# The last pair's x goes through its table ahead of the shared weight, in the periods of pairs 58 and 59

### What does this kernel compute?

```python
# x (128, 64, 1024) f32, itok (128,) in 0..15, cond_w (16, 64, 64) f32
# w_q (1024, 1024) int8, scale (1024,) f16, bias (1024,) f16
W = cond_w[itok]                              # one 64x64 table per batch
y = einsum('bct,bcd->bdt', x, W)              # product with the table
w = w_q.astype(float16) * scale[None, :]
out = x + (einsum('bsi,io->bso', y, w) + bias)
```

### What does the change do?

The pair `LAST` (63) is computed the other way round. Its x is loaded as it lies into `end_x` at the start. In the periods of pairs 56 and 57 ScalarE and VectorE split a batch of it each into a high and a low part. In the periods of pairs 58 and 59 TensorE multiplies a batch each by its table (`end_third`, two matmuls of 512 columns), behind the first four blocks of the pair's first half, into the `g_ps` tiles of the other parity; ScalarE and VectorE add up its parts in `end_y`. In the SyncE periods 59 and 60, 16 transfers within SBUF bring it into the quarters layout `xq`, and from there it goes through transposition, split and the weight product like each other pair. VectorE then adds `end_x` plus bias to the weight product. One of the three last stores is issued by ScalarE's queue. The last two rounds of four pairs stand outside the loop, where before it was one.

```diff
     GROUPS = [0, 2, 1, 3]
     LAST = PAIRS - 1
     END_PIECES = [slice(0, NH), slice(NH, NH + NH // 2), slice(NH + NH // 2, O)]
+    FIRST_SPLIT = LAST - 7
+    FIRST_THIRD = FIRST_SPLIT + 2
     EARLY = 5
     KH = KT // 2
...
         both = [sb(f"both{s}", [P, O], fp32) for s in range(TWO)]
         res = [sb(f"res{s}", [P, O], fp32) for s in range(SLOTS)]
-        end_w = [sb(f"end_w_{n}", [P, P], fp32r) for n in ("hi", "lo")]
-        end_g = [sb(f"end_g_{n}", [P, O], fp32r) for n in ("hi", "lo")]
+        end_x = sb("end_x", [P, T], fp32)
+        end_g = [sb(f"end_g{b}", [P, T], fp32r) for b in range(BP)]
+        end_w = [sb(f"end_w{b}", [P, 2 * D], fp32r) for b in range(BP)]
+        end_y = sb("end_y", [P, T], fp32)
         g_ps = [[pb(f"g_ps{s}_{h}", [P, NH], fp32) for h in range(HALVES)] for s in range(TWO)]
         o_ps = [pb(f"o_ps{b}", [P, O], fp32) for b in range(BP)]
-        end_ps = g_ps[(LAST - 1) % TWO]
         s_cond = sem("cond_loaded")
         s_table = sem("table_loaded")
...
                     period(r * SLOTS + s, s, r)
             one(0)
-            with eng.Fori(1, ROUNDS - 1) as r:
+            with eng.Fori(1, ROUNDS - 2) as r:
                 one(r)
+            one(ROUNDS - 2)
             one(ROUNDS - 1)
             for s in range(extra):
                 period(PAIRS + s, s, ROUNDS)
...
             load_x(0, 0)
             def period(pair, s, r):
-                if exists(pair + SLOTS):
+                if exists(pair + SLOTS) and not (isinstance(pair, int) and pair + SLOTS == LAST):
                     sp.wait_ge(s_xt, pair + 1)
                     load_quarters(pair + SLOTS, s)
-                if exists(pair + 1):
+                if isinstance(pair, int) and FIRST_THIRD < pair <= FIRST_THIRD + BP:
+                    b = pair - FIRST_THIRD - 1
+                    sp.wait_ge(s_xt, LAST - SLOTS + 1)
+                    sp.wait_ge(s_end_y, b + 1)
+                    for q in range(b * NQ // BP, (b + 1) * NQ // BP):
+                        for g in GROUPS:
+                            sp.dma_start(xq[LAST % SLOTS][g * Q:(g + 1) * Q, q, :],
+                                         end_y[q * Q:(q + 1) * Q, g * TQ:(g + 1) * TQ]).then_inc(s_end_xq, DMA)
+                if exists(pair + 1) and not (isinstance(pair, int) and pair + 1 == LAST):
                     t = (s + 1) % SLOTS
                     at_least(sp, s_out[t], DMA * (r + (s + 1) // SLOTS))
                     load_x(pair + 1, t)
...
                                          ).then_inc(s_last_out, DMA)
                     else:
                         for n, c in enumerate(END_PIECES):
-                            sp.wait_ge(s_end_res, n + 1)
-                            sp.dma_start(out_pairs[LAST, :, c], res[LAST % SLOTS][:, c]).then_inc(s_last_out, DMA)
+                            if n != 1:
+                                sp.wait_ge(s_end_res, n + 1)
+                                sp.dma_start(out_pairs[LAST, :, c], end_x[:, c]).then_inc(s_last_out, DMA)
                 elif exists(pair - 2):
                     t = (s - 2) % SLOTS
                     sp.wait_ge(s_res, pair - 1)
                     sp.dma_start(pair_of(out_pairs, pair - 2), res[t][:, :]).then_inc(s_out[t], DMA)
+            sp.dma_start(end_x[:, :], x_pairs[LAST, :, :]).then_inc(s_end_x, DMA)
             rounds(sp, period, 2)
             for s in range(SLOTS):
                 sp.wait_ge(s_out[s], DMA * (ROUNDS - (s >= (LAST - 1) % SLOTS)))
...
                 if exists(pair + 1):
                     pool.wait_ge(s_g, HALVES * pair)
                     take_low(pair + 1, (s + 1) % TWO)
-                if exists(pair):
+                if isinstance(pair, int) and pair == LAST:
+                    pool.wait_ge(s_end_lo, BP)
+                    nc.gpsimd.tensor_tensor(end_x[:, :], end_x[:, :], bias_bc[:, :], ALU.add).then_inc(s_end_xb, 1)
+                elif exists(pair):
                     add_bias(s, r)
             rounds(pool, period, 2)
...
             take_down(1)
             g_high(2, 0, 1)
-            def end_high(h):
-                act.wait_ge(s_g, HALVES * LAST + h + 1)
-                nc.scalar.activation(end_g[0][:, cols(h)], g_ps[LAST % TWO][h][:, :], ACT.Copy).then_inc(s_end_hi, 1)
-            def end_pick():
-                act.wait_ge(s_end_zero, 2)
-                for b in range(BP):
-                    c = act.value_load(cond_sb[0:1, LAST * BP + b:LAST * BP + b + 1], min_val=0, max_val=S - 1)
-                    for n in range(2):
-                        nc.scalar.activation(end_w[n][rows(b), rows(b)],
-                                             parts[rows(b), bass.ds(c, 1), n * D:(n + 1) * D].bitcast(fp32)
-                                             .rearrange("p a d -> p (a d)"), ACT.Copy).then_inc(s_end_w, 1)
+            def end_high(b):
+                if b == 0:
+                    act.wait_ge(s_end_x, DMA)
+                nc.scalar.activation(end_g[b][rows(b), :], end_x[rows(b), :], ACT.Copy).then_inc(s_end_hi, 1)
+            def end_pick(b):
+                c = act.value_load(cond_sb[0:1, LAST * BP + b:LAST * BP + b + 1], min_val=0, max_val=S - 1)
+                nc.scalar.activation(end_w[b][:, :],
+                                     parts[:, bass.ds(c, 1), b * D:(b + 2) * D].bitcast(fp32)
+                                     .rearrange("p a d -> p (a d)"), ACT.Copy).then_inc(s_end_w, 1)
+            def end_take_down(b, two):
+                act.wait_ge(s_end_o, b + 1)
+                for h in range(HALVES):
+                    nc.scalar.activation(end_y[rows(b), cols(h)], g_ps[two][h][rows(1 - b), :], ACT.Copy
+                                         ).then_inc(s_end_down, 1)
             def end_turn():
...
                         act.wait_ge(s_both, BP * (LAST - 1))
                         nc.scalar.activation(low[rows(b), cols(h)], o_ps[b][rows(1 - b), cols(h)], ACT.Copy
                                              ).then_inc(s_low, 1)
-                end_high(0)
             def period(pair, s, r):
                 if isinstance(pair, int) and pair >= LAST:
                     if pair == LAST:
                         g_high(LAST - 1, (LAST - 1) % TWO, 1)
-                        end_pick()
                         end_turn()
                     else:
-                        end_high(1)
+                        act.wait_ge(s_end_res, 2)
+                        act.dma_start(out_pairs[LAST, :, END_PIECES[1]], end_x[:, END_PIECES[1]]
+                                      ).then_inc(s_last_out, DMA)
                     return
                 if isinstance(pair, int) and pair < 3:
                     return
...
                 if exists(pair + 1):
                     act.wait_ge(s_g, HALVES * pair)
                     take_high(pair + 1, (s + 1) % TWO)
+                if isinstance(pair, int) and FIRST_SPLIT <= pair < FIRST_THIRD:
+                    end_high(pair - FIRST_SPLIT)
+                    end_pick(pair - FIRST_SPLIT)
+                if isinstance(pair, int) and FIRST_THIRD <= pair < FIRST_THIRD + BP:
+                    end_take_down(pair - FIRST_THIRD, (s + 1) % TWO)
                 if exists(pair):
                     act.wait_ge(s_o, BP * (pair - 1))
                     g_high(pair, s % TWO, 0)
...
             nc.vector.memset(one_row[0:1, :], 1.0).then_inc(s_one, 1)
             def transpose(pair, s, r, two):
-                dve.wait_ge(s_xq[s], DMA * NQ * (r + 1))
+                if isinstance(pair, int) and pair == LAST:
+                    dve.wait_ge(s_end_xq, DMA * NQ * NQ)
+                else:
+                    dve.wait_ge(s_xq[s], DMA * NQ * (r + 1))
                 nc.vector.transpose(xt[two][:, :, :].rearrange("p j (q c) -> p q j c", c=Q),
                                     xq[s][:, :, :].rearrange("p q (j t) -> p q j t", t=Q)).then_inc(s_xt, 1)
...
             add_up(1, 1)
             g_low(2, 0, 1)
-            def end_low(h):
-                dve.wait_ge(s_end_hi, h + 1)
-                nc.vector.tensor_tensor(end_g[1][:, cols(h)], g_ps[LAST % TWO][h][:, :],
-                                        end_g[0][:, cols(h)].bitcast(fp32), ALU.subtract).then_inc(s_end_lo, 1)
+            def end_low(b):
+                dve.wait_ge(s_end_hi, b + 1)
+                nc.vector.tensor_tensor(end_g[b][rows(1 - b), :], end_x[rows(b), :],
+                                        end_g[b][rows(b), :].bitcast(fp32), ALU.subtract).then_inc(s_end_lo, 1)
+            def end_add_up(b, two):
+                for h in range(HALVES):
+                    dve.wait_ge(s_end_down, HALVES * b + h + 1)
+                    done = nc.vector.tensor_tensor(end_y[rows(b), cols(h)], g_ps[two][h][rows(b), :],
+                                                   end_y[rows(b), cols(h)], ALU.add)
+                done.then_inc(s_end_y, 1)
             def end_sum(h, c):
-                end = res[LAST % SLOTS]
```

(59 more changed lines are left out.)

### What did one profiled run look like?

How to read it: one execution, slowest core, us unless ns; L and a number is a source line. 1 busy time by engine, 2 the same in 40 slices (tenths; PEclk the granted TensorE clock), 3 DMA queues, 4 the chain that set the end, 5 groups by cost and what they waited for, 6 DMA issues and landing times.

```text
span 551.4 us, 9465 instructions
## 1 busy us (share of the span) xinstructions
PE 546.7 (99%) x2331; PEld 436.0 (79%) x2331; DVE 422.0 (77%) x464; ACT 391.8 (71%) x591; POOL 439.5 (80%) x202
## 2 busy tenths in 40 slices
PE   9999999999999999999999999999999999999997
PEld 4788888888888888888888888888888888888885
DVE  7888778778777787777787787777777877877865
ACT  5986776767777777767667767777776676676773
POOL 3589787887887887877977878878778779778785
PEclk9999999999999999999999999999999999999999
DMA  8947655655656656557556556566565575575323
GB/s 237 277 136 252 217 175 179 222 165 184 195 181 195 193 181 197 175 167 224 180 167 210 176 185 202 176 193 189 168 214 184 175 203 176 175 215 166 115 114 114
DMA packets 57306, 102.68 MB, mean 186 GB/s; under 512 B 6449, under 2 KB 40498, under 8 KB 57298
## 3 DMA queue, kind: packets, MB, share of 16 engines
q1 hardware_dynamic: 56402, 101.80, 59.7%
q10 hardware_dynamic: 896, 0.79, 0.5%
HBM read 69.01 MB, written 33.55 MB: 186 GB/s over the span
## 4 chain that ended last, share of the span: by engine, by line
PE 99%; DVEq 0%; issue 0%; DVE 0%
PE g_ps L581 86%; PE o_ps L645 11%; PE o_ps L593 1%; PE g_ps L597 1%; PE g_ps L672 0%; PE o_ps L610 0%; DVEq L89 0%; DVE idle L462 0%; DVE res L539 0%; DVEq L538 0%
## 5 line engine op out<-in xcount | busy, mean ns | idle before, releaser
L581 PE MATMUL g_ps<-w,xt_lo 128*128 128x512 f32 x1016 | 402.3, 396 | 0.0
L581 PE MATMUL g_ps<-w,xt_hi 128*128 128x512 f32 x1016 | 401.5, 395 | 0.0
L342 ACT ACTIVATE gg<-g_ps 64x512 fp32r<-64x512 f32 x252 | 149.5, 593 | 122.4 <-PE g_ps L581 119.1
L581 PEld LDWEIGHTS g_ps<-w,xt_lo 128*128 128x128 f32 x1016 | 191.3, 188 | 46.2
L581 PEld LDWEIGHTS g_ps<-w,xt_hi 128*128 128x128 f32 x1016 | 190.5, 188 | 46.0 <-issue 0.6
L263 POOL TENSOR_TENSOR res<-res,both 128x1024 f32<-128x1024 f32 x62 | 149.7, 2415 | 87.2 <-DVE both L499 87.2
L477 DVE TENSOR_TENSOR gg<-g_ps,gg 64x512 fp32r<-64x512 f32 x252 | 173.6, 689 | 48.3 <-ACT gg L342 42.3
L499 DVE TENSOR_TENSOR both<-o_ps,low 64x1024 f32<-64x1024 f32 x124 | 151.6, 1222 | 68.3 <-ACT low L365 66.4
L257 POOL TENSOR_TENSOR xt_lo<-xt,xt_hi 128x1024 fp32r<-128x1024 f32 x62 | 149.3, 2409 | 9.4 <-ACT xt_hi L329 9.4
L267 POOL TENSOR_TENSOR res<-res,bias_bc 128x1024 f32<-128x1024 f32 x64 | 137.8, 2154 | 0.0
L365 ACT ACTIVATE low<-o_ps 64x1024 f32<-64x1024 f32 x124 | 125.7, 1014 | 3.1 <-PE o_ps L645 1.6
(11 more groups left out here) (39 smaller groups left out, 35.7 us busy)
## 6 DMA issues: line engine op xcount, KB each, us to landing
res<-in_x_dram SPq DMA_DIRECT2D x64, 512.0 KB, 4.3
xq<-in_x_dram SPq DMA_DIRECT2D x252, 128.0 KB, 3.2
out_dram<-res SPq DMA_DIRECT2D x62, 512.0 KB, 3.0
out_dram<-res SPq DMA_DIRECT2D x3, 256.0 KB, 2.0
xq<-in_x_dram ACTq DMA_DIRECT2D x4, 128.0 KB, 3.7
wq_words<-in_L_ffn_w_q_dram SPq DMA_DIRECT2D x4, 128.0 KB, 4.4
table<-in_L_cond_weights_dram SPq DMA_DIRECT2D x2, 256.0 KB, 5.4
wq_words<-in_L_ffn_w_q_dram ACTq DMA_DIRECT2D x4, 64.0 KB, 3.0
```

The costliest lines, as they stand in the source:

```text
L342: nc.scalar.activation(gg[two][b][rows(b), cols(h)], g_ps[two][h][rows(b), :], ACT.Copy).then_inc(s_ghi, 1)
L581: last = nc.tensor.matmul(g_ps[two][h][:, :], part[two][:, k, :], w[:, k, cols(h)], start=(k == 0 and part is xt_hi), stop=(k == KT - 1 an ...
```

### How long did it take before?

| | us |
|---|---|
| time, median of 3 | 554.07 |
| profiled execution, its own time | 553.26 |
| its span | 551.4 |
| TensorE (PE) busy | 546.7 (99%) |
| VectorE (DVE) busy | 422.0 (77%) |
| ScalarE (ACT) busy | 391.8 (71%) |
| GpSimd (POOL) busy | 439.5 (80%) |
| chain of waits, TensorE's share | 99% |
| chain of waits, L581 / L645 | 86% / 11% |

### What was predicted before the run?

TensorE was taken to bound the kernel, at the end too. The terms -2.15 (end matmuls), -0.05 (stores), +0.93 (new matmuls) and +1.65 (stalls) sum to +0.4 us: 554.4 us, between 553.0 and 555.6.

### Did it help?

The edit cost 0.87% of the run time.

| | before | changed |
|---|---|---|
| time, median us | 553.98 (553.33 to 555.14, 6 runs) | 558.92 (557.52 to 559.99, 6 runs) |
| ratio, 95% interval | | 1.0087 [1.0068, 1.0106] |
| profiled execution, its time / span | 553.26 / 551.4 | 557.52 / 555.5 |

What follows compares the result with a forecast made beforehand.

Steps and rivals of the forecast that it cites:

- The eight matmuls at the end are worth 2.15 us: Kernel end: the eight L672 matmuls go, so TensorE's last matmul ends at 545.88, not 548.03: 2.15 us less.
- Four matmuls come in for 0.93 us: Periods 58 and 59: two new TensorE matmuls in each, adding 0.93 us.
- TensorE waits 0.95 us in period 58 for VectorE's low part: Period 58: new matmuls due at 496.91, VectorE's subtraction ends only at 497.78; about 0.95 us of TensorE idle.
- way to a slower end: Extra VectorE work keeps it late over several periods, TensorE stops again: 2 us more, 556.5 us; chance of slower 0.11.
- 0.7 us more in period 59: Period 59: four new copies and additions of 64x512 push VectorE's addition back; estimated 0.7 us more TensorE stall.
- The stores behind the last matmul end 0.0 to 0.1 us earlier: After TensorE's last matmul: stores issued from two queues end hardly earlier, 0.0 to 0.1 us gained.
- Waits cost only themselves: Unstated: TensorE's stalls in periods 58 and 59 entered the sum as +1.65 us, with no term for the clock.
- Without any stall 552.8 us: Whole kernel: the time if TensorE's stalls in periods 58 and 59 did not occur, 552.8 us.
- The 16 transfers cost nothing: Transfers of the last pair's x: more than a period remains until their transposition, so no cost.

Runs made afterwards that it cites:

- the fastest variant: Changed kernel with the two subtractions' first operand in PSUM and the table matmuls behind 16 matmuls: 552.89 us, 0.9982 of the kernel before.

### Why was the prediction wrong?

The forecast was no change, 554.4 us (553.0 to 555.6); measured were 558.92 us, 4.94 more than before.

The main cause: two VectorE subtractions of 64x1024 with both operands in SBUF ran while GpSimd was reading SBUF too, and each took 3.24 us where it takes 1.22 with GpSimd quiet. VectorE ended the low part of pair 57 3 us late, TensorE stood idle for 3.17 us in period 58 (in a second profile 3.13 us, with the clock at half behind it). With one operand moved to PSUM, and nothing taken off the amount of work, a batch took 1.28 us, TensorE's wait fell to 0.52 us, and the kernel took 555.27 us, 3.65 us less. With both operands left in SBUF but the subtraction held back until GpSimd's addition had ended, it took 1.22 us: its form is not what made it slow.

Step by step:

- *The eight matmuls at the end are worth 2.15 us.* Right: the changed kernel goes from its last weight matmul straight to VectorE's additions, and the eight matmuls had taken 2.16 us in the chain of waits.
- *Four matmuls come in for 0.93 us.* Right in amount of work, low in cost: behind a wait a pair of them took 0.69 to 0.70 us and not 0.47. Without waits they took 0.46 and 0.47 us.
- *TensorE waits 0.95 us in period 58 for VectorE's low part.* This is the step that failed. The place, the tile and the engine waited for were right; the size was 3.17 us. It was read from the kernel before, where the subtraction ends at 497.78, as if VectorE kept its times. The forecast priced VectorE's new additions in periods 58 and 59, and left out its new subtractions in periods 56 and 57, as a term of the sum; they stood only in the way to a slower end. In the kernel before, VectorE idled 0.45 + 0.78 us in period 56 and 1.00 + 1.25 us in period 57, 3.5 us in all. Two subtractions at 1.22 us would fit in that; two at 3.24 us are 6.5 us, 3.0 too many, and the low part did end at 501.04, 3.0 us after 497.78 plus the opening's 0.27.
- *0.7 us more in period 59, as the new copies and additions push VectorE back.* Close: 0.46 us of wait for VectorE's low part of pair 58, and 0.23 us by which the first matmuls behind it were slower.
- *The stores behind the last matmul end 0.0 to 0.1 us earlier.* Not so: from the last matmul to the end of the span it took 3.5 us, and 3.4 before.
- *Waits cost only themselves.* Not said, but assumed. TensorE's granted clock had been 1.00, 2.4 GHz, in the periods ahead; after 3.13 us of idle in the second profile of the changed kernel it went through 0.72 to 0.50, that is 1.2 GHz, and came back within 5 us. That cost 1.54 us in this execution. Filling the wait with matmuls of zeros, which add nothing behind it, took the kernel from 558.77 to 557.63 us, with intervals that overlap. The 1.4 us between the median of the changed kernel and its first profiled execution (mean clock 0.999, against 0.996 to 0.997 in the others) is of this size; that the clock fell at this place in those others too is inferred from their mean, not seen. The Trainium skill, TensorE: Matmul & The Clock Gate, section "What's actually happening", says that the throttled state is the default and activity releases it; the trace agrees, with 0.50 after the idle time and 1.00 once matmuls had run again.
- *Without any stall 552.8 us.* Right: with the PSUM operand and the table matmuls behind 16 matmuls the kernel took 552.89 us, 0.9982 [0.9972, 0.9992] of the kernel before, with no wait of TensorE's left in periods 57 to 59. This kernel leaves out the low part of the last pair's x, so it shows what the order of the work is worth, 1.1 us, and a complete kernel with that time was not measured. The operands and the places of the side work took back more than five times that (558.92 less 552.89 is 6.0 us).
- *The strongest way to a slower end is VectorE late over several periods, 556.5 us.* The right mechanism, but priced at 2 us above the forecast of 554.4, where the kernel came out 4.5 us above it, and given too small a chance.
- *The 16 transfers cost nothing.* Right: they landed in 1.8 us (median), and no wait of VectorE's transposition for them shows.

Why GpSimd matters: in the changed kernel the subtraction began 0.24 us behind a GpSimd subtraction and ended 1.09 us behind its end, nearly the 1.22 us that it takes alone; then GpSimd's addition took 3.14 us for 2.15, about the 1.1 us for which VectorE was at work. So one waited for the other in turn, and they did not share. The Trainium skill, SBUF — State Buffer, section "SBUF: two separate sides", states that VectorE and GpSimd take one pair of SBUF ports by an exclusive lock, and that a VectorE instruction with two SBUF inputs needs it against a GpSimd one that reads SBUF. The trace agrees in both directions (3.24 for 1.22, 3.14 for 2.15), and the PSUM operand shows the way round it (1.28 and 2.15). By that rule the loop's other VectorE additions and subtractions never wait for GpSimd, as each has one operand in PSUM; the trace agrees, with 0.69 us for each of the 252 low parts on average.

What stays open: 0.27 us of the first profiled execution lies in the opening, which differs from execution to execution (TensorE waited there 0.8 us in that one, not at all in another of the same kernel, and 2.0 us in one of the fastest variant). Nothing ties it to the change. The last store took 2.2 us in most profiles and 4.2 us in two, those of the PSUM operand and of the filled wait; this adds 2 us to their spans and is not explained either. It bears on the kernel with the PSUM operand: its TensorE ended its last matmul at 548.11, 0.08 us behind the kernel before, and yet its median is 1.3 us above; whether the last store took long in its other executions too is not recorded.

### What carries over to other kernels?

Work that is put in the shadow of TensorE has to be priced on every engine it lands on, with that engine's idle time of the very periods: here 3.5 us of VectorE's idle time had room for the 2.6 us that the subtractions took with a PSUM operand (TensorE's wait was then 0.52 us), but not for 6.5. Before a VectorE instruction with two SBUF operands is added beside busy GpSimd work, look for one that ran so in the trace, and if there is none, count on it to wait for GpSimd's instruction, or give it a PSUM operand. And a wait of about 3 us in a stream of matmuls is to be priced at more than its length, as the clock may fall behind it: by 1.54 us in the profile that shows it.

### What did the runs show of the hardware?

- A VectorE subtraction of 64x1024 fp32 with both operands in SBUF: 1.22 us with GpSimd quiet, 3.22 to 3.26 us when it began 0.2 us behind a GpSimd subtraction of 2.4 us; the GpSimd addition behind it 3.12 to 3.15 us for 2.15.
- The same number of elements with one operand in PSUM: 1.28 us (in two instructions), not held up beside GpSimd.
- A wait of 3.13 us took TensorE's granted clock from 1.00 to 0.50 in one execution, one of 3.17 us left it at 1.00 right after in another; with a wait of 3.98 us it was at 0.50 for some 6 us. After waits of 1.29 and 0.52 us in the stream it is not seen to fall; after one of 1.98 us in the opening of one execution it fell to 0.50.
- The first matmuls behind a wait cost 0.23 us more than in the stream (two in 0.70 us, four in 1.16 us).
